# Reordering the second step, the mask's caps and the negative thresholds in a layer kernel (attention and ternary feed-forward)

**Profiler page.** The page is one execution under the profiler, slowest core; times in us unless marked ns, Lnnn a source line. Parts: engine busy times, 40 slices in busy tenths (PEclk is TensorE's granted clock), DMA queues, the critical chain, the costliest instruction groups (busy, mean ns, idle before and its releaser), DMA issues.

```text
span 230.8 us, 4478 instructions
## 1 busy us (share of the span) xinstructions
PE 225.7 (98%) x1434; PEld 182.8 (79%) x1434; DVE 188.0 (81%) x400; ACT 126.2 (55%) x232; POOL 121.9 (53%) x141
## 2 busy tenths in 40 slices
PE   7998999999999999999999999999999999999995
PEld 7897898888977789758977699758977798769574
DVE  2799999889899989799898989799879946684353
ACT  2487566654755455556445746555455745455461
POOL 1260766689626732576435841574436922565350
PEclk9999999999999999999999999999999999999999
DMA  6984450000415040511215040603123040200202
GB/s 193 346 293 148 125 174 12 0 6 1 90 25 159 1 91 3 118 64 36 55 31 151 0 91 0 182 0 67 24 59 123 0 94 1 91 4 0 91 0 91
DMA packets 17661, 17.54 MB, mean 76 GB/s; under 512 B 1136, under 2 KB 17392, under 8 KB 17648
## 3 DMA queue, kind: packets, MB, share of 16 engines
q1 hardware_dynamic: 17104, 16.85, 26.1%
q10 hardware_dynamic: 544, 0.52, 0.7%
HBM read 7.41 MB, written 4.19 MB: 50 GB/s over the span
## 4 chain that ended last, share of the span: by engine, by line
PE 85%; DVE 9%; issue 2%; ACT 1%; POOL 1%; ACTq 0%; DVEq 0%; POOLq 0%
PE a_bank L348 32%; PE up L464 31%; PE d_bank L489 16%; DVE xn L865 3%; PE up L525 2%; DVE stats L846 1%; DVE hid L992 1%; PE d_bank L512 1%; DVE zw_lo L871 1%; PE up L504 1%; PE a_bank L489 1%; DVE xs L998 1%; DVE xT_lo L871 1%; PE up L505 1%; DVE x2T_lo L871 1%
## 5 line engine op out<-in xcount | busy, mean ns | idle before, releaser
L1216 POOL TENSOR_TENSOR hid_lo<-hid,hid_hi 128x512 f16<-128x512 f32 x39 | 50.7, 1309 | 24.5 <-ACT hid_hi L692 24.5
L464 PE MATMUL up<-x2T_hi,w12T 128*128 128x512 f32 x176 | 54.0, 425 | 0.0
L992 DVE TENSOR_TENSOR hid<-up,gate 128x512 f32<-128x512 f32 (+1 forms) x48 | 32.9, 686 | 18.3 <-ACT gate L682 16.2
L464 PE MATMUL up<-x2T_lo,w12T 128*128 128x512 f16 (+1 forms) x176 | 46.6, 383 | 0.0
L682 ACT ACTIVATE gate<-up 128x512 f32<-128x512 f32 x40 | 23.9, 597 | 36.2 <-PE up L464 36.1
L865 DVE TENSOR_SCALAR xn<-xs,mv,rstd 128x256 f32<-128x256 f32 (+1 forms) x64 | 40.8, 719 | 2.6 <-POOL rstd L1201 2.3
L1223 POOL TENSOR_TENSOR at_lo<-sc_sq,at_hi 128x512 fp32r<-128x512 f32 (+1 forms) x16 | 18.4, 1162 | 40.2 <-ACT at_hi L674 40.2
L464 PEld LDWEIGHTS up<-x2T_hi,w12T 128*128 128x128 f32 x176 | 31.9, 189 | 7.9
L464 PEld LDWEIGHTS up<-x2T_lo,w12T 128*128 128x128 f16 (+1 forms) x176 | 15.8, 109 | 20.5 <-issue 11.2
L692 ACT ACTIVATE hid_hi<-hid 128x512 fp32r<-128x512 f32 x40 | 25.1, 627 | 9.8 <-DVE hid L992 9.6
L348 PE MATMUL a_bank<-zw_hi,xT_hi 128*128 128x256 f32 (+2 forms) x88 | 28.1, 319 | 0.4 <-DVE zw_lo L871 0.3
(11 more groups left out here) (142 smaller groups left out, 451.0 us busy)
## 6 DMA issues: line engine op xcount, KB each, us to landing
xs<-in_L_attn_x_dram SPq DMA_DIRECT2D x7, 512.0 KB, 3.6
out_dram<-xs SPq DMA_DIRECT2D x7, 512.0 KB, 3.2
w_n<-turned SPq DMA_DIRECT2D x24, 128.0 KB, 2.7
wat<-turned SPq DMA_DIRECT2D x20, 128.0 KB, 2.7
w_n<-in_L_ffn_w_dram SPq DMA_DIRECT2D x2, 640.0 KB, 6.8
w_n<-in_L_ffn_w_dram SPq DMA_DIRECT2D x1, 704.0 KB, 8.1
wat<-in_L_attn_w_attn_dram SPq DMA_DIRECT2D x1, 512.0 KB, 4.5
xs<-in_L_attn_x_dram SPq DMA_DIRECT2D x1, 256.0 KB, 3.2
```

Of the source, the lines that this page charges most:

```text
L464: last = pe.matmul(up_bank[n % 2][g][:, :], w[:, k, c, :], part[:, k, :], start=(lows == 0 and k == 0), stop=(lows == 1 and k == KD - 1))
L992: dve.tensor_tensor(hid[rows, n % 2, :], up_bank[n % 2][1 if n < HC else 0][rows, :], gate[rows, n % 2, :], ALU.mult).then_inc(hid_ready, 1)
L1216: pool.tensor_tensor(o, i, h.bitcast(F32), ALU.subtract).then_inc(hid_lo_ready, 1)
```

**Timings so far.**

- median of 3 runs: 233.13 us (232.85 to 233.29)
- profiled execution, time: 232.81 us
- profiled execution, span: 230.8 us
- TensorE matmul busy: 225.7 us (98%)
- VectorE busy: 188.0 us (81%)
- ScalarE busy: 126.2 us (55%)
- GpSimd busy: 121.9 us (53%)
- TensorE's waits for other engines' work, whole run: 1.2 us for `ones`, 0.6 us for `sc_pos`, 0.3 us for `zw_lo`
- granted TensorE clock: 1.00 in every stretch

**Computes.**

```python
def attn(x, w_attn, w_o):          # x: (8, 512, 256), windows of W = 128 tokens
    q, k, v = split(x @ w_attn.T, 3); q = q / W
    # each window of queries sees its own window of keys and the one before
    sim = where(keep, einsum('bwie,bwje->bwij', bq, bk2), 0.0)
    return einsum('bwij,bwje->bwie', square(relu(sim)), bv2).reshape(...) @ w_o.T

def quantize(w):                   # ternary weights
    gamma = mean(abs(w))
    return clip(round(w / (gamma + 1e-8)), -1, 1)

def ffn(x, w1, w2, w3):            # w1, w2: (704, 256), w3: (256, 704)
    hidden = sigmoid(x @ quantize(w1).T) * (x @ quantize(w2).T)
    return hidden @ quantize(w3).T

x = x + attn(layernorm(x), w_attn, w_o)
x = x + ffn(layernorm(x), w1, w2, w3)
```

**Modification.** The caps of the mask, and the bfloat16 identities behind them, are written by GpSimd before it computes the deviations of the second sequence, once the first sequence is normalised, and no longer after them. VectorE writes only the positive thresholds; GpSimd writes the negative ones with a multiplication by -1, at four places in its order, and a new semaphore, `nthr_ready`, orders their readers. In the written-out second step, ScalarE takes `hid_high` and `gates` of sequence 1 in the order of the loop, and GpSimd computes the deviations of both halves of sequence 2 in one place, after the second `hid_low`.

```diff
@@ -146,7 +146,7 @@
         comp_hi, comp_done = sem("comp_hi"), sem("comp_done")
         wo_turned = sem("wo_turned")
         part_zeroed, part_ready = sem("part_zeroed"), sem("part_ready")
-        total_ready, thr_ready = sem("total_ready"), sem("thr_ready")
+        total_ready, thr_ready, nthr_ready = sem("total_ready"), sem("thr_ready"), sem("nthr_ready")
         ternary_ready, below3_ready = sem("ternary_ready"), sem("below3_ready")
         tails_ready = sem("tails_ready")
         prep_full, prep_drained = sem("prep_full"), sem("prep_drained")
@@ -812,16 +812,16 @@
             squares(2, 1)
             gates(1, 1)
             hid_high(1, 0)
+            hid_high(1, 1)
             x_high_landed(3, 0)
-            hid_high(1, 1)
             gates(1, 2)
             x_high_landed(3, 1)
+            gates(1, 3)
             hid_high(1, 2)
-            gates(1, 3)
+            gates(1, 4)
             hid_high(1, 3)
-            gates(1, 4)
+            gates(1, 5)
             hid_high(1, 4)
-            gates(1, 5)
             with act.Fori(3, B - 1) as i:
                 step(i, True)
             step(B - 1, False)
@@ -1005,10 +1005,9 @@
                    .then_inc(total_ready, 1)
                 dve.wait_ge(total_ready, w + 1)
                 half_mean, half_eps = 0.5 / (H * D), 0.5 * QUANT_EPS
-                for t, sign in ((thr, 1.0), (nthr, -1.0)):
-                    for rows, c in [(slice(0, P), w)] + ([(tail_rows, 3)] if tail_rows else []):
-                        dve.tensor_scalar(t[rows, c:c + 1], abs_total[rows, w:w + 1], sign * half_mean, sign * half_eps,
-                                          ALU.mult, ALU.add).then_inc(thr_ready, 1)
+                for rows, c in [(slice(0, P), w)] + ([(tail_rows, 3)] if tail_rows else []):
+                    dve.tensor_scalar(thr[rows, c:c + 1], abs_total[rows, w:w + 1], half_mean, half_eps,
+                                      ALU.mult, ALU.add).then_inc(thr_ready, 1)
 
             def compare(out, src, t, c, op):
                 dve.tensor_scalar(out, src, t[:, c:c + 1], None, op).then_inc(ternary_ready, 1)
@@ -1047,18 +1046,20 @@
             normalise(1, mv1, rstd1, rstd1_ready, 3, xn1, xn1_ready)
             thresholds(0, slice(TAIL, P))
             z_low(0, (1,))
-            dve.wait_ge(thr_ready, 4)
+            dve.wait_ge(thr_ready, 2)
             compare(above12[:, 0:HC, :], w12_n[:, 0:HC, :], thr, 0, ALU.is_gt)
             u_low(0)
             x_low(1)
             dve.wait_ge(caps_ready, 4)
             mask(0, 0)
             thresholds(1, slice(0, TAIL))
+            dve.wait_ge(nthr_ready, 1)
             compare(below12[:, 0:HC, :], w12_n[:, 0:HC, :], nthr, 0, ALU.is_lt)
             mask(0, 1)
-            dve.wait_ge(thr_ready, 8)
+            dve.wait_ge(thr_ready, 4)
             compare(above12[:, HC:2 * HC, :], w12_n[:, HC:2 * HC, :], thr, 1, ALU.is_gt)
             z_low(1)
+            dve.wait_ge(nthr_ready, 2)
             compare(below12[:, HC:2 * HC, :], w12_n[:, HC:2 * HC, :], nthr, 1, ALU.is_lt)
             add_half(0, 0)
             half_stats(0, 0)
@@ -1075,7 +1076,7 @@
             mask(1, 0)
             mask(1, 1)
             moments(2, stats1, stats1_done, mv1, mv1_ready)
-            dve.wait_ge(thr_ready, 10)
+            dve.wait_ge(thr_ready, 5)
             compare(above3[:, :, 0:H], w3_n[:, :, :], thr, 2, ALU.is_gt)
             compare(above3[:, :, H:H3], w3_n[:, :, HC * P:H], thr, 2, ALU.is_gt)
             hidden(0, 0)
@@ -1224,6 +1225,11 @@
                                        ALU.subtract).then_inc(at_lo_ready, 1)
 
 
+            def negate(c, thresholds_done):
+
+                pool.wait_ge(thr_ready, thresholds_done)
+                pool.tensor_scalar(nthr[:, c:c + 1], thr[:, c:c + 1], -1.0, None, ALU.mult).then_inc(nthr_ready, 1)
+
             def copy_w3(c0, c1):
 
                 pool.tensor_copy(w3T_16[:, c0:c1, :], w3T[:, c0:c1, :].bitcast(F32)).then_inc(w3_copied, 1)
@@ -1244,7 +1250,7 @@
                                pattern=[[-1, P]], channel_multiplier=1).then_inc(consts_ready, 1)
             for h in range(2):
                 inv_std(h, mv1, mv1_ready, 2 * h + 2, veps1, veps1_ready, rstd1, rstd1_ready, slice(2 * h, 2 * h + 2))
-            inv_std1(1)
+            pool.wait_ge(xn1_ready, NB)
             pool.memset(cap01[:, :, :, :], BIG).then_inc(zeroed, 1)
             pool.memset(cap23[:, :, :], BIG).then_inc(zeroed, 1)
             pool.wait_ge(zeroed, 5)
@@ -1258,14 +1264,19 @@
             pool.wait_ge(consts_ready, 1)
             pool.tensor_copy(ident_bf[:, :], ident[:, :]).then_inc(consts_ready, 1)
             pool.tensor_scalar(nident_bf[:, :], ident[:, :], -1.0, None, ALU.mult).then_inc(consts_ready, 1)
+            inv_std1(1)
+            negate(0, 2)
             at_low(0)
-            pool.wait_ge(thr_ready, 8)
+            negate(1, 4)
+            negate(3, 4)
+            pool.wait_ge(nthr_ready, 3)
             for t, out, op in ((thr, above12, ALU.is_gt), (nthr, below12, ALU.is_lt)):
                 pool.tensor_scalar(out[:, 2 * HC, :], w12_n[:, 2 * HC, :], t[:, 3:4], None, op).then_inc(tails_ready, 1)
             inv_std2(0)
 
+            negate(2, 5)
             pool.wait_ge(w3_loaded, 16)
-            pool.wait_ge(thr_ready, 10)
+            pool.wait_ge(nthr_ready, 4)
             pool.tensor_scalar(below3[:, :, H:H3], w3_n[:, :, HC * P:H], nthr[:, 2:3], None, ALU.is_lt)\
                 .then_inc(below3_ready, 1)
             pool.tensor_scalar(below3[:, :, 0:H], w3_n[:, :, :], nthr[:, 2:3], None, ALU.is_lt).then_inc(below3_ready, 1)
@@ -1292,9 +1303,8 @@
             hid_low(0, 5)
             at_low(2)
             hid_low(1, 0)
-            inv_std2(2, (0,))
             hid_low(1, 1)
-            inv_std2(2, (1,))
+            inv_std2(2)
             hid_low(1, 2)
             hid_low(1, 3)
             hid_low(1, 4)
```

**Estimate beforehand.** TensorE was taken as the bound outside the two changed stretches, start-up and end of the second step. Terms 0.57 + 0.3 + 0.29 = 1.16 us off 233.13 gave 232.0 us, range 231.4 to 232.9.

**Effect.** Faster: a run takes 0.77% less time than it did.

The changed kernel takes 231.19 us (median of 6 runs, 230.5 to 231.65), where the kernel before took 233.14 us beside it (232.5 to 233.42). The ratio is 0.9923, with a 95% interval of 0.9907 to 0.994, so 1.95 us came off. The forecast was 232.0 us.

What follows compares the result with a forecast made beforehand.

Steps and rivals of the forecast that it cites:

- the end of the second step: ScalarE's last gate and GpSimd's second-half deviations come earlier, so TensorE's 0.29 us wait for z's low part goes.
- Normalising without the caps: Start-up, VectorE: the second sequence's four blocks take 1.46 us instead of 2.26, 0.80 less, once GpSimd writes caps earlier.
- The first mask 1.14 us earlier: Start-up, VectorE: faster normalising (0.80 us) and negative thresholds taken off (0.34 us) bring the mask up to 1.14 us earlier.
- TensorE keeps 0.87 us of the start-up: Start-up, TensorE: regains its 0.57 us mask wait and an estimated 0.3 us of small waits; the rest is swallowed.
- Negating on GpSimd costs nothing: GpSimd negates the second column after its attention work, about when VectorE wants it; nothing was counted for that.
- The rival: VectorE waits for a negative threshold behind GpSimd's 1.3 us attention subtraction; kernel ends at 233.8 us; chance of slower 0.07.

**Why the prediction was right in direction and too small.**

The direction was right, and so was the place of both gains. The time was forecast at 232.0 us and came out at 231.19 beside 233.14 before: 1.95 us gained, where 1.16 were forecast. Most of what is missing is one term, the end of the second step, and the reason given for that term was not the one that counted.

**The main cause.** TensorE is the bound, and it waited less for VectorE in two stretches: 1.00 us less in the start-up and 0.93 us less around the end of the second step, counted between the same matmuls of the two traces. VectorE was late in both mostly because its normalising ran while GpSimd worked on tiles of its own. In the start-up four blocks took 2.26 us beside the caps and 1.38 without them; with the caps moved alone the start-up is 0.76 us shorter and the kernel takes 231.97 us, where the one before took 232.67. With the negative thresholds moved alone it is 0.64 us shorter, and the kernel takes 232.33 us against 232.91. In the second step two blocks took 2.82 us beside two of GpSimd's low parts in a row, and 1.78 us after the change; with the old order on both engines and only one of these low parts held back until the blocks were normalised, they took 1.86 us, TensorE got the whole 0.93 us back, and the kernel took 230.90 us, where the one before took 232.91.

**Normalising without the caps: 0.80 us less.** Right. It was worked out as twice the 0.73 us of two undisturbed blocks; measured 2.26 - 1.38 = 0.88 us. The Trainium skill, "SBUF — State Buffer", section "SBUF: two separate sides", has VectorE and GpSimd share a pair of ports by an exclusive lock, where the one that comes second waits for the whole instruction of the other. The traces agree: two blocks that take 0.74 us undisturbed took 2.82 beside two GpSimd instructions of 1.3 us each, of which the last ended 0.30 us ahead of them (79.53 and 79.83 us), and 1.86 beside one.

**The first mask 1.14 us earlier.** Right. From the start of the four blocks to the mask it was 6.89 us and is 5.75.

**TensorE keeps 0.87 us of the start-up: the listed wait of 0.57, and an estimated 0.3 at the scores and at the second half of the next product.** Close in the sum, 1.00 us, and partly by luck in its parts. The listed wait was worth 0.71 us, counted between the same matmuls. The scores, at 18 us, gave back 0.34. The second half of the product gave nothing back and lost 0.21: VectorE is now ready for the second thresholds 0.30 us before TensorE has summed for them, so the second mask comes later behind the first, and TensorE waits 0.24 us for it. The last 0.16 us come in pieces of less than 0.1 us further on. The parts do not add: caps alone gave 0.76 us, negative thresholds alone 0.64, both together 1.00. Each change alone already takes away the whole 0.34 us at 18 us, and that stall can be saved only once.

**Negating on GpSimd costs nothing.** Right. The first negation runs at 16.71 us, five microseconds ahead of its reader, and VectorE's comparisons show no idle time ahead of them.

**The end of the second step is worth 0.29 us, because the last gate and the second half's deviations come earlier.** This is the step that failed, in its size and in its reason: it was worth 0.93 us. What it had right is the path: when the normalising ends earlier, the transpose, the last hidden product and the low part of z end earlier, and TensorE waits less.

The size was read from the wrong place. 0.29 us was the idle time that the list of waits gives TensorE there. First, the stall was longer than that: between the starts of the matmuls on both sides lay 0.91 us, where 0.37 are needed, so 0.54 were lost. The recorded length of a matmul overlaps the next one's start (a product of 256 columns is listed with 0.28 us and the next starts 0.12 behind it), and so a list of gaps takes each short stall for shorter than it is. Second, VectorE was not only late once. It stayed late into the next step, and there TensorE stalled again, 0.36 us from the last score products but one to the hidden product behind them, which the list does not have at all. With both old orders put back and the start-up left changed, the kernel took 231.93 us, both stalls came back and the stretch took 26.51 us as before, where it takes 25.58.

The reason was another too. The normalising of the two blocks ended earlier mainly because it was shorter, 1.78 us and not 2.82; it started only 0.25 us earlier against TensorE's z product (0.99 us ahead of it, and 0.74 before). With both old orders and one low part held back, it started 0.73 us ahead, as before, the last gate stood behind the fifth high part, as before, and TensorE still got the whole 0.93 us. So the orders helped because they put a pause between two of GpSimd's low parts beside the normalising. The forecast said nothing of that meeting, and that the term had the right sign is in this respect luck.

The Trainium skill, "Perfetto Trace Analysis", section "Identifying the Most-Contended Engine", warns that TensorE's matmul busy share does not tell how close a kernel is to its limit, since matmuls are pipelined. This case agrees: TensorE is 98% busy in both profiles, though one span is 1.6 us shorter.

**Which engine's order did it.** The prediction gave both a part. With GpSimd's order put back alone the kernel took 231.20 us and lost nothing. With ScalarE's order put back alone it took 231.21 us; in its profile the stretch around the second step's end was 0.14 us longer and the one ahead of it 0.17 us, so about 0.6 of the 0.93 us stay. The mean spans of all runs, 229.0 us with GpSimd's old order and 229.1 with ScalarE's, do not show those 0.31 us, and where they come from was not followed.

**The rival (VectorE waits for a negative threshold, and the kernel ends at 233.8 us) did not come.** VectorE was never behind GpSimd's attention subtraction for a negative threshold: the second one was written at 25.52 us, right behind that subtraction, and its reader started at 26.08.

What stays open: the first product with the value weights started between 13.94 and 14.49 us in the profiles, also where the code up to it is the same, and no run here says why.

**What to carry to other kernels.**

Where TensorE is the bound and pipelined, size a stall by the distance between the starts of two matmuls, against the same distance where nothing stalls, and then look for the next stall that the same late engine causes one stage on. Where VectorE normalises from SBUF (the on-chip memory) to SBUF, look at what GpSimd does in that time. Two GpSimd instructions back to back cost it most, and a wait that puts one of them behind the normalising was worth as much here as reordering two engines (0.93 us of TensorE's time each). Two fixes of one stall don't add up.

**What the runs showed of the hardware that was not expected.**

GpSimd's instructions were longer in such meetings too: the deviations of two blocks took 0.71 us alone and 1.26 us at 75.71 us in the kernel before, while VectorE ran a low part and a hidden product. Caps that GpSimd only fills and selects slowed VectorE's normalising (2.26 us and 1.38), not only operations that read two tiles. And taking five of VectorE's smallest instructions away, each on one column, brought TensorE 0.64 us where nothing else was changed: they stood at three places of VectorE's order, with 0.34, 0.20 and 0.14 us.
